# Second layer of a transformer: routing and dispatch to experts batch by batch beside the attention's projection

**Profile.** The page is one execution under the profiler, slowest core; times in us unless marked ns, Lnnn a source line. Parts: engine busy times, 40 slices in busy tenths (PEclk is TensorE's granted clock), DMA queues, the critical chain, the costliest instruction groups (busy, mean ns, idle before and its releaser), DMA issues.

```text
span 1735.0 us, 24501 instructions
## 1 busy us (share of the span) xinstructions
PE 1435.2 (83%) x7305; PEld 622.0 (36%) x7306; DVE 1063.0 (61%) x2606; ACT 951.6 (55%) x1253; POOL 338.4 (20%) x463
## 2 busy tenths in 40 slices
PE   4776499999989998999999998999999872008992
PEld 2555355555556651222222222222222141005661
DVE  3432566565433328899999998999999166002224
ACT  1342376666645440587777777777787930004551
POOL 3001200010054430000000000000000042673552
PEclk9996699999989995799999999999999985558996
DMA  9500000000012332000000000000000010112215
GB/s 289 130 1 1 0 1 1 2 0 1 1 37 80 84 91 73 1 19 19 19 19 20 19 20 21 19 20 20 19 1 1 1 48 1 45 42 67 68 41 162
DMA packets 57859, 65.28 MB, mean 38 GB/s; under 512 B 8168, under 2 KB 45694, under 8 KB 57351
## 3 DMA queue, kind: packets, MB, share of 16 engines
q1 hardware_dynamic: 53383, 56.27, 11.5%
q0 software_dynamic: 4352, 7.50, 1.5%
HBM read 32.81 MB, written 32.19 MB: 37 GB/s over the span
## 4 chain that ended last, share of the span: by engine, by line
PE 48%; DVE 30%; issue 10%; POOL 6%; ACT 3%; DMA 2%; DVEq 1%; SPq 0%; POOLq 0%; ACTq 0%
DVE m L1683 22%; PE banks L1004 5%; PE banks L1163 5%; PE banks L1121 5%; PE banks L1072 4%; PE banks L1301 3%; PE banks L1309 3%; POOL slot_rows L614 3%; PE banks L871 3%; PE banks L872 3%; PE banks L873 3%; PE banks L889 2%; PE banks L865 2%; PE banks L1150 2%; PE banks L1027 1%
## 5 line engine op out<-in xcount | busy, mean ns | idle before, releaser
L1683 DVE TENSOR_REDUCE m<-banks 128x1 f32<-128x512 f32 x1024 | 634.3, 682 | 42.4 <-PE banks L1121 37.7
L781 ACT ACTIVATE shared<-banks 128x1024 f32<-128x1024 f32 x512 | 498.3, 1022 | 137.2 <-PE banks L1150 135.7
L1121 PE MATMUL banks<-shared 48*128 48x512 bf16 x1024 | 351.4, 404 | 25.8 <-DMA shared<-k_parts 8.1
L1150 PE MATMUL banks<-shared 51*128 51x512 bf16 x1024 | 267.3, 385 | 7.8 <-ACT shared L781 3.5
L1163 PE MATMUL banks<-shared,v_unit 128*9 128x512 f32 x2048 | 269.4, 598 | 0.9 <-ACT shared L781 0.5
L1121 PEld LDWEIGHTS banks<-shared 48*128 48x128 bf16 x1024 | 84.6, 94 | 435.2 <-DVE m L1683 408.7
L853 ACT ACTIVATE shared<-banks,ffn_b 128x360 f32<-128x360 f32 x96 | 53.8, 560 | 183.6 <-PE banks L1301 182.5
L1004 PE MATMUL banks<-shared,moe_w 128*128 128x512 f32 x288 | 146.7, 592 | 0.0
L1567 DVE TENSOR_TENSOR shared<-shared,banks 128x512 f32<-128x512 f32 x128 | 87.9, 687 | 93.7 <-ACT shared L712 75.3
L703 ACT ACTIVATE shared<-banks 128x512 f32<-128x512 f32 x144 | 85.8, 596 | 88.8 <-PE banks L873 88.8
L871 PE MATMUL banks<-part,up_lo 128*128 128x512 f32 x144 | 105.9, 736 | 0.0
(11 more groups left out here) (248 smaller groups left out, 1958.2 us busy)
## 6 DMA issues: line engine op xcount, KB each, us to landing
q_parts<-shared SPq DMA_DIRECT2D x48, 128.0 KB, 2.3
k_parts<-shared SPq DMA_DIRECT2D x48, 128.0 KB, 2.3
shared<-q_parts SPq DMA_DIRECT2D x64, 96.0 KB, 2.5
shared<-k_parts SPq DMA_DIRECT2D x64, 96.0 KB, 2.6
slot_rows<-far_row SPq DMA_DIRECT2D x1, 4455.0 KB, 37.2
shared<-slot_rows SPq DMA_DIRECT2D x8, 556.9 KB, 4.8
token_rows<-zero_row SPq DMA_DIRECT2D x1, 4096.0 KB, 48.0
shared<-token_rows SPq DMA_DIRECT2D x16, 256.0 KB, 5.9
```

Of the source, the lines that this page charges most:

```text
L781: act.activation(PB[:, (s % 4) * 2 * BLK:(s % 4 + 1) * 2 * BLK], bank(pair_of_banks, 2), ACT.Exp, scale=SCALE1).then_inc(M["d_read"], 1)
L1121: pe.matmul(bank(MAXBANKS[which]), QS[rows, q0:q0 + P], KS[rows, k0:k0 + BLK], start=True, stop=True)\
L1150: last = pe.matmul(bank(first + hh), KS[rows, k0:k0 + P], QM[rows, q0:q0 + BLK], start=True, stop=True)
L1683: dve.tensor_reduce(m_2[:, col:col + 1], bank(MAXBANKS[which]), AX_X, ALU.max).then_inc(M["d_maxread"], 1)
```

**Timings so far.**

| | before |
|---|---|
| median of 3 runs | 1734.24 us (1734.02 to 1736.17) |
| the profiled execution's own time | 1736.74 us |
| its span | 1735.0 us |
| PE busy | 1435.2 us (83%) |
| DVE busy | 1063.0 us (61%) |
| ACT busy | 951.6 us (55%) |
| POOL busy | 338.4 us (20%) |
| slot_rows filled ahead of use | 4455.0 KB, 37.2 us to landing |

**Task.**

```python
x = x + ga * _L1_attn_ref(h, ...)           # ends in out @ proj_w + proj_b
h = _layernorm(x, axis=-1) * (1 + cb) + sb
# _L1_ffn_ref(h): E = 8, K = 2, CAP_RATIO = 1.05
gates = jax.nn.softmax(xf @ Wg.T, axis=-1)
topw, topi = jax.lax.top_k(gates, K)
C = int(round(K * T * CAP_RATIO / E))
e_ord = topi.T.reshape(-1)                  # all first choices, then all second ones
oh = jax.nn.one_hot(e_ord, E, dtype=jnp.int32)
cnt = jnp.take_along_axis(jnp.cumsum(oh, 0) - oh, e_ord[:, None], 1)[:, 0]
within = cnt < C
...
h = jax.nn.gelu(jnp.einsum('ecd,edh->ech', buf, W1) + b1[:, None, :], approximate=False)
y = jnp.einsum('ech,ehd->ecd', h, W2) + b2[:, None, :]
...
out = jnp.einsum('tk,tkd->td', cw, y_tk)
x = x + gb * out
```

**Modification.** Routing goes by batches of 8 tiles, four times, inside the projection's loop, one batch behind it. The place of a choice in its expert no longer waits for all tiles: first choices are counted among first ones and second among second ones, by matmuls over one-hots with a running count of earlier batches. First choices fill each expert's slots of one DRAM buffer from the bottom, second choices those of another from the top (slot CAP - 1 downwards). When an expert is loaded, both buffers are, and VectorE takes the second where the slot number is at or above the expert's count of first choices. GpSimd issues the stores of a batch as soon as its indices are there, between the roots of later half batches. The rows to be dispatched are turned back on TensorE and copied by ScalarE, in place of two operations on GpSimd. The loops of the projection are unrolled, and the copies that staged the attention's rows are gone. In the attention the memset that signalled a division is gone, and the two operations that join maxima come one item later.

```diff
-        slot_rows = nc.dram_tensor("slot_rows", (ROWS1, RW), F32, kind="Internal").ap()
+        slot_rows = nc.dram_tensor("slot_rows", (2 * ROWS1, RW), F32, kind="Internal").ap()
...
-                sp.dma_start(x_rows[e % 2][0:ST, :].rearrange("p (n c) -> p n c", c=RW),
-                             slot_view[:, e, :, :]).then_inc(x_loaded[e % 2], 16)
+                for k, dst in ((0, x_rows[e % 2]), (1, x_more[e % 2])):
+                    sp.dma_start(dst[0:ST, :].rearrange("p (n c) -> p n c", c=RW),
+                                 slot_view[:, k, e, :, :]).then_inc(x_loaded[e % 2], 16)
...
+            def dispatch(b, first, end):
+                pool.wait_ge(M["e_kept"], 2 * b + 2)
+                pool.wait_ge(M["g_ready"], b + 1)
+                for i in range(first, end):
+                    t, k = b * BT + i % BT, i // BT
+                    pool.indirect_dma_start(slot_rows, bass.IndirectOffsetOnAxis(ap=g_index.bitcast(I32)[:, 2 * t + k:2 * t + k + 1], axis=0),
+                                            h_rows[:, t * RW:(t + 1) * RW], None, bounds_check=2 * ROWS1 - 1, oob_is_err=False)\
+                        .then_inc(M["dispatched"], 16)
+
+            for it in range(4):
+                inverse_root("e", it, KT)
             pool.wait_ge(M["filled"], 32)
-            pool.wait_ge(M["e_kept"], NBLK)
-            pool.wait_ge(M["g_ready"], 1)
-            for k in range(2):
-                for t in range(TILES):
-                    n = k * TILES + t
-                    pool.indirect_dma_start(slot_rows, bass.IndirectOffsetOnAxis(ap=g_index.bitcast(I32)[:, n:n + 1], axis=0),
-                                            h_rows[:, t * RW:(t + 1) * RW], None, bounds_check=ROWS1 - 1, oob_is_err=False)\
-                        .then_inc(M["dispatched"], 16)
+            dispatch(0, 0, 4)
+            inverse_root("e", 4, KT)
+            dispatch(0, 4, 16)
+            inverse_root("e", 5, KT)
+            dispatch(1, 0, 4)
+            inverse_root("e", 6, KT)
+            dispatch(1, 4, 16)
+            inverse_root("e", 7, KT)
+            for b in (2, 3):
+                dispatch(b, 0, 16)
...
+            def keep_rows(it):
+                rows = h_rows[:, it * KT * RW:(it + 1) * KT * RW].rearrange("p (t c) -> p t c", c=RW)[:, :, 0:P]
+                act.wait_ge(M["e_rows"], it + 1)
+                act.activation(rows, bank(5).rearrange("p (t c) -> p t c", c=P), ACT.Copy).then_inc(M["e_kept"], 1)
...
+            for it in range(NBLK + 1):
+                if it < NBLK:
+                    scale_out(it)
+                if it >= 3 and it % 2:
+                    exponentials((it - 3) // 2)
+                if it + 1 < NBLK:
+                    rows_in(it + 1)
+                if it:
+                    tokens2_in(it - 1)
+                    keep_rows(it - 1)
+            exponentials(NB - 1)
...
+            def rows_back(it):
+                if it:
+                    pe.wait_ge(M["e_kept"], it)
+                turn(5, f_r[it % 2], KT, "e_rows")
...
+            def ranks(b):
+
+                w = 2 * E1
+                oh = g_ohb[:, b * BT * w:(b + 1) * BT * w]
+                out = bank(6)[:, b * BT * w:(b + 1) * BT * w]
+                pe.wait_ge(M["g_count"], b + 1)
+                pe.matmul(out, before[:, :], oh, start=True, stop=False)
+                if b:
+                    pe.matmul(out.rearrange("p (t c) -> p t c", c=w), onesb[:, :],
+                              g_run[b].unsqueeze(1).broadcast_to([P, BT, w]), start=False, stop=False)
+                for t in range(BT - 1):
+                    last = pe.matmul(out[:, (t + 1) * w:].rearrange("p (t c) -> p t c", c=w), onesb[:, :],
+                                     oh[:, t * w:(t + 1) * w].unsqueeze(1).broadcast_to([P, BT - 1 - t, w]),
+                                     start=False, stop=(t == BT - 2))
+                last.then_inc(M["g_rank"], 1)
+
+            pe.wait_ge(M["tri_made"], 1)
+            turn_rows(0)
+            for it in range(NBLK + 1):
+                if it < NBLK:
+                    project_out(it)
+                if it + 1 < NBLK:
                     turn_rows(it + 1)
-                turn_back(it)
-                if not first:
-                    logits2(it - 2)
-
-            turn_rows(0)
-            step(0, True, False)
-            step(1, True, False)
-            with pe.Fori(2, NBLK - 1) as it:
-                step(it, False, False)
-            step(NBLK - 1, False, True)
-            for it in (NBLK - 2, NBLK - 1):
-                tokens2_in(it)
-                logits2(it)
-
-            pe.wait_ge(M["g_count"], 1)
-            pe.wait_ge(M["tri_made"], 1)
-            pe.matmul(bank(0), before[:, :], g_ohb, start=True, stop=True)
-            pe.matmul(bank(1), onesb[:, :], g_ohb, start=True, stop=True).then_inc(M["g_count"], 1)
+                if it < NBLK:
+                    turn_back(it)
+                if it:
+                    tokens2_in(it - 1)
+                    logits2(it - 1)
+                    rows_back(it - 1)
+                if it >= 3 and it % 2:
+                    ranks((it - 3) // 2)
+            ranks(NB - 1)
+            pe.wait_ge(M["g_step"], PRESET1 + (NB - 1) * ROUTE1 + 13)
+            pe.matmul(bank(7)[:, 0:2 * E1], onesb[:, :], g_run[NB], start=True, stop=True).then_inc(M["g_rank"], 1)
...
-                    pe.wait_ge(x_loaded[e % 2], (e // 2 + 1) * 16)
+                    pe.wait_ge(M["x_merged"], e + 1)
...
+            def join_maxima(u, pair, n):
+                halves = m_2[:, pair * 32:(pair + 1) * 32].rearrange("p (h t k) -> p t h k", h=2, k=2)
+                n3 = m_n[:, pair * BT * 2:(pair + 1) * BT * 2].rearrange("p (t h) -> p t h", h=2)
+                dve.wait_ge(M["d_maxread"], n)
+                if not (isinstance(u, int) and u == 0):
+                    dve.wait_ge(M["d_nm3"], (u - 1) * 2 + pair + 1)
+                dve.tensor_tensor(n3, halves[:, :, :, 0], halves[:, :, :, 1], ALU.max).then_inc(M["d_nmax"], 1)
...
+                if i == 32:
+                    join_maxima(u, 0, n)
+                if i == 0 and not (isinstance(u, int) and u <= 1):
+                    join_maxima(u - 1, 1, n)
+                if i == 63 and isinstance(u, int) and u in (0, NB * NG - 1):
+                    join_maxima(u, 1, n + 1)
...
-                dve.wait_ge(M["d_maxread"], sums_at(u, qh) + 1)
-                dve.memset(o_done[:, :], 0.0).then_inc(M["d_onorm"], 1)
...
+            def route(b):
+
+                link = chain("g_step", PRESET1 + b * ROUTE1)
+                here = slice(b * BT, (b + 1) * BT)
+                of = lambda x, k: x.rearrange("p (t k) -> p t k", k=k)[:, here, :]
+                wide = lambda x: x[:, here].unsqueeze(2).broadcast_to([P, BT, E1])
+                lg, sh, ex = of(bank(4)[:, 0:TILES * E1], E1), of(g_sh, E1), of(g_ex, E1)
+                gx, r1, r2 = of(g_x, E1 + 7), of(g_r1, E1 + 7), of(g_r2, E1 + 7)
+                g8, gv = of(g_8, 8), of(g_v, 8)
+                dve.wait_ge(M["e_logits"], 2 * b + 2)
+                link(dve.tensor_reduce(g_mx[:, here], lg, AX_X, ALU.max))
+                link(dve.tensor_tensor(sh, lg, wide(g_mx), ALU.subtract))
+                dve.wait_ge(M["g_exp"], b + 1)
+                link(dve.tensor_reduce(g_sum[:, here], ex, AX_X, ALU.add))
+                link(dve.reciprocal(g_sum[:, here], g_sum[:, here]))
+                link(dve.tensor_tensor(gx[:, :, 0:E1], ex, wide(g_sum), ALU.mult))
+                for t in range(BT):
+                    last = dve.max(g8[:, t, :], gx[:, t, 0:E1])
+                link(last)
+                link(dve.tensor_copy(gv[:, :, 0:1], g8[:, :, 0:1]))
+                for t in range(BT):
+                    last = dve.match_replace(out=r1[:, t, :], in_to_replace=gv[:, t, :], in_values=gx[:, t, :], imm_value=GONE)
+                link(last)
+                link(dve.tensor_copy(gv[:, :, 1:2], g8[:, :, 1:2]))
+                for t in range(BT):
+                    last = dve.match_replace(out=r2[:, t, :], in_to_replace=gv[:, t, :], in_values=gx[:, t, :], imm_value=GONE)
+                link(last)
+
+                oh = g_ohb.rearrange("p (t k e) -> p t k e", k=2, e=E1)[:, here, :, :]
+                link(dve.tensor_scalar(oh[:, :, 0, :], r1[:, :, 0:E1], GONE, None, ALU.is_equal))
+                dve.scalar_tensor_tensor(out=oh[:, :, 1, :], in0=r2[:, :, 0:E1], scalar=GONE, in1=oh[:, :, 0, :],
+                                         op0=ALU.is_equal, op1=ALU.subtract).then_inc(M["g_count"], 1)
+                dve.wait_ge(M["g_count"], b + 1)
+                link(dve.tensor_reduce(g_cnt, oh.rearrange("p t k e -> p (k e) t"), AX_X, ALU.add))
+                link(dve.tensor_tensor(g_run[b + 1], g_run[b], g_cnt, ALU.add))
+                bp, rp = (x.rearrange("p (n e) -> p n e", e=E1) for x in (g_bp, g_rp))
+                ohn = oh.rearrange("p t k e -> p (t k) e")
```

(177 more changed lines are left out.)

68 lines of the change are left out of this document (20 added, 48 removed).

**Estimate beforehand.** The prediction took GpSimd's queue of 64 indirect stores, started earlier, to set the end of the dispatch. Its terms, -48 + 8 - 2 = -42 us, gave 1692 us, between 1678 and 1708.

**Effect.** Faster: a run takes 2.9% less time than it did.

| | before | after |
|---|---|---|
| median | 1734.54 us (1734.02 to 1736.17, 4 runs) | 1683.66 us (1682.45 to 1684.77, 4 runs) |
| the profiled execution's own time | 1736.74 us | 1682.45 us |
| its span | 1735.0 us | 1680.7 us |

The ratio is 0.9706, with a 95% interval of 0.9691 to 0.9722: 50.9 us less.

What follows compares the result with a forecast made beforehand.

Steps and rivals of the forecast that it cites:

- GpSimd's queue sets the end: Dispatch: stores begin near 1425; 64 x 1.27 us, four roots and slips end about 1513 instead of 1561, removing 48 us.
- 2 us of slips: Dispatch: 2 us allowed for slips in GpSimd's queue of stores and roots.
- 1487: Routing: the time by which the last batch's routing should be ready, before its turn in GpSimd's queue.
- Routing by batches: Routing: 32 tiles took 32 us, much of it per instruction, so 10 us estimated for 8 tiles.
- Attention: Attention: losing a memset and a wait per division and moving the joins gains 2 us.
- What is given back: Expert loads, merges and slowed stores: costs of 8 us in all, set against the gain.
- the doubled load ahead of the first block: Before the first expert block: loading two blocks, where one landed after 4.8 us, adds 2 us.
- its merge: Before the first expert block: merging 1188 columns costs 1.6 us plus its mask, so 2 us.
- the later merges: Expert MLP: seven later merges on a VectorE busy 36 of 146 us, 2 us allowed.
- stores slowed beside a busy VectorE: Dispatch: 2 us allowed for GpSimd's stores slowing while VectorE is busy.
- The other side, slower by held-up expert blocks: Expert MLP: merges and loads delay TensorE over 5 us per block, stores slow to 1.4 us; about 1745 us; chance of slower 0.03.

**Why the prediction was right, and where its sizes were off.**

**Main cause.** The kernel fell from 1734.5 to 1683.7 us mainly because GpSimd's 64 indirect stores into the experts' slots, 1.27 us each, no longer wait for the routing of all tiles. They begin 35 us after the attention (1380.4 to 1415.5) in place of 88 us (1391.2 to 1479.5), and run beside the projection and routing of the later batches. From the end of the attention to the last store it took 169.0 us before and 120.3 after. With everything of the change kept, but the stores held until the last batch was routed, the kernel took 1741.4 us, above the kernel before. So the overlap carries all of the gain behind the attention, and pays for what the rest of the change costs there. Another 7.8 us were gained in the attention itself.

**GpSimd's queue sets the end: right.** The prediction had 64 stores, four roots and 2 us of slips behind a first store 34 us after the attention, and 48 us gained. Stores and roots took 85.1 us from the first store's start to the last one's, each root adding 1.1 us; there were no slips, the first store came 1 us later than forecast, and 48.7 us were gained. The last batch's indices came 97 us after the attention, as forecast (1487 on the clock of the kernel before, with the attention's end at 1391), and 4 us ahead of their turn (ready at 1477.5, first used at 1481.5). That is a thin margin. Where GpSimd stood waiting for indices, in the kernel before, 1.0 us passed from the last index to the first store (1478.5 to 1479.5), which leaves about 3 us; and had a store taken 1.1 us, the 48 ahead of them would have been through some 8 us sooner by my estimate, and the routing would have been the limit.

**Routing by batches: right for one batch and for the end of the last.** The prediction assumed 10 us for a batch of 8 tiles; the four took 10.6, 10.9, 11.8 and 11.4 us, from the first reduction over the logits to the last index. Together that is 44.7 us, where all 32 tiles at once took 32.5: a quarter of the tiles isn't a quarter of the time for an instruction. The first reduction over the logits took 0.42 us for 32 tiles and takes 0.22 for 8. The routing doesn't hide beside the projection either: it stands in VectorE's one queue, and the half batches behind it wait. The trace of GpSimd shows it: the fourth root, behind the first batch's routing, came after 14.06 us of waiting for VectorE, the three ahead of it after 3.8 to 6.4. The prediction's 1487 for the last indices already lay 8.5 us behind the 1478.5 of the kernel before, though it gave no working for it. With the stores held, the last indices came 95.8 us after the attention, against 87.3 before. How these 8.5 us divide between routing in parts, the rows now turned back on TensorE and TensorE's lower clock was not separated. They cost the changed kernel nothing, since GpSimd's queue is longer. With the stores running it was 97.1 us: a root may now stand behind a store, which fits the 1.3 us more, but that wasn't tested.

**Attention: direction right, size wrong.** The prediction gave 2 us to dropping a memset per division and moving the joins, the instructions that combine the row maxima of two halves, one item later. It was 7.8 us, the largest error of the sum: undoing both alone brought the kernel to 1692.8 us. Put back one at a time, the memset with its wait cost 2.5 us between the first and the last row maximum, the joins 5.8. VectorE sets the pace there, so a stall in its queue is paid in each of the 32 groups of 32 reductions. In the half of the groups that a loop runs, a join that waits for the reduction just ahead costs 0.24 us and the memset 0.15; in the unrolled half it is 0.13 and 0.06. Both together make 0.39 us (21.59 against 21.20) and 0.18 us (21.27 against 21.09); why the loop pays more was not tried.

**What is given back: too high by half.** The prediction set 8 us: 2 for the doubled load ahead of the first block, 2 for its merge, 2 for the later merges, 2 for stores slowed beside a busy VectorE. Measured were 2.1 us (a load of 6.90 against 4.80), 1.9 us (from landing to the first transpose 2.03 against 0.14; the merge itself takes 1.50), 0.7 us, and nothing: a store into the slots takes 0.97 us with VectorE busy as without, and a first store behind a root 1.10. With 0.5 us more around the landing of the last store and the issue of the first load it is 5.2 us from the last store to the end; without the second load and the merge, which leaves the rows of second choices out, the kernel took 1678.8 us, 4.9 us less.

**The other side, slower by held-up expert blocks, didn't come.** It would have needed TensorE to wait in each expert's blocks; it is busy 135 of 140 us there, and the later loads have three blocks of time to land.

Sum: -7.8 - 48.7 + 5.2 = -51.3 us, against 50.9 measured and 42 forecast. Of the 9 us between, 5.8 lie in the attention, 2.8 in the price that was set too high and 0.7 in the stores.

The Trainium skill says, in "GPSIMD Engine Reference", section "4. When to use GPSIMD", that for a DMA issued there a pair of GpSimd's cores generates the descriptors. No trace here shows the cores, but the trace agrees with GpSimd as the limit rather than the transfers: it is occupied 0.97 us of each 1.27, while the DMA engines are busy 15% of that stretch.

**What to carry to other kernels.**

If one engine's queue has a fixed length behind a barrier, look for what its first item truly needs: give it that early, even if the work ahead gets longer in total, and check that the last item's input still arrives before its turn (here with 3 to 4 us left). A count over all items, such as a place in an expert's buffer, can be split by letting the second kind fill a buffer of its own from the other end, at the price of one more load and a merge. In a loop where one engine sets the pace, count the waits that it makes on its own last result: moving such an instruction one item later took 5.8 us off without removing any work.

**What was not expected of the hardware.**

A wait of VectorE on its own preceding instruction costs time even where the engine has work queued. Reductions are recorded with 682 ns each but start every 0.62 us when none waits for the one ahead; with a join that waits in between, 0.23 us pass between one's end and the next one's start. The Trainium skill, "VectorE: DVE Perf Modes", section "The DRAIN you can't avoid", reports a chain of copies that took the same time with a semaphore behind each as with one at the end. That doesn't carry over to these reductions, where the place of one wait decided between 21.44 us per group and 21.20. Its remark that a next instruction that isn't held starts earlier agrees with the 0.62 us: where neighbours overlap, a wait for the one just ahead has something to lose, which is how I read the difference.

Indirect stores into the slots kept their 1.27 us with VectorE's routing and TensorE at work beside them; the forecast had allowed 2 us for contention. Beside VectorE's merge (120x1188, predicated copy, 1.50 us) a store is slowed: each of the seven stores to the tokens that met a later merge took 1.69 to 1.70 us in place of 1.00, and none did in the kernel without merges. It costs the kernel at most the 0.7 us of the later blocks, where TensorE, busy 135 of 140 us, sets the pace; in a stretch that GpSimd's queue limits, such a merge would cost some 0.7 us each time by this estimate.
